# FFN's inner layer with its index on partitions: float32 weights in two row tiles, bias inside gelu, W2 split once per expert

## Time and profile before

| | us |
|---|---|
| median of 3 runs | 789.2 (788.18 to 789.33) |
| the profiled execution's own time | 786.71 |
| its span on the core | 784.9 |
| TensorE busy (95% of the span) | 744.9 |
| ScalarE busy (61%) | 481.9 |
| VectorE busy (55%) | 430.2 |
| GpSimd busy (28%) | 217.7 |

### The profile page before, as it was taken

The page is one execution under the profiler, slowest core; times in us unless marked ns, Lnnn a source line. Parts: engine busy times, 40 slices in busy tenths (PEclk is TensorE's granted clock), DMA queues, the critical chain, the costliest instruction groups (busy, mean ns, idle before and its releaser), DMA issues. The chain is left out here.

```text
span 784.9 us, 12562 instructions
## 1 busy us (share of the span) xinstructions
PE 744.9 (95%) x4313; PEld 478.2 (61%) x4313; DVE 430.2 (55%) x812; ACT 481.9 (61%) x665; POOL 217.7 (28%) x309
## 2 busy tenths in 40 slices
PE   7999999999999999999999999999999856799996
PEld 5778888887777887623333323323574444689895
DVE  4888777729966764084432202202357724668885
ACT  4432222446222325799999999999657333568884
POOL 6344444314533331230000000000002544534442
PEclk9999999999999999999999999999999788989999
DMA  8231111101124524115726409500354777542100
GB/s 242 47 69 41 54 53 53 54 1 39 42 81 161 147 41 58 25 24 112 132 103 88 80 1 232 82 10 1 123 180 163 176 199 213 137 134 65 45 19 6
DMA packets 56575, 69.38 MB, mean 88 GB/s; under 512 B 16946, under 2 KB 45018, under 8 KB 56520
## 3 DMA queue, kind: packets, MB, share of 16 engines
q1 hardware_dynamic: 49184, 62.32, 31.7%
q0 software_dynamic: 2576, 5.25, 2.3%
q10 hardware_dynamic: 4760, 1.08, 0.7%
HBM read 50.01 MB, written 14.55 MB: 82 GB/s over the span
## 5 line engine op out<-in xcount | busy, mean ns | idle before, releaser
L876 ACT ACTIVATE pexp<-psum 128x1024 f32<-128x1024 f32 x256 | 236.5, 1135 | 2.7 <-PE psum L1778 2.6
L863 ACT ACTIVATE hid<-psum,b_col 128x512 f32<-128x512 f32 x96 | 66.1, 689 | 162.7 <-PE psum L1686 124.5
L1791 PE MATMUL psum<-pexp,v_ones 128*32 128x512 f32 x1024 | 136.2, 604 | 0.4 <-ACT pexp L876 0.4
L1778 PEld LDWEIGHTS psum<-q_stack,k_stack 48*128 48x128 f32 x512 | 44.0, 183 | 114.7 <-ACT pexp L876 103.5
L1110 DVE SCALAR_TENSOR_TENSOR hl<-hid,scale_col,hh 128x341 fp32r<-128x341 f32 x192 | 104.7, 586 | 3.4
L1778 PE MATMUL psum<-q_stack,k_stack 48*128 48x512 f32 x512 | 106.1, 471 | 0.0
L1258 DVE TENSOR_SCALAR hh<-hid,scale_col 128x341 fp32r<-128x341 f32 x192 | 71.1, 412 | 57.4 <-ACT hid L863 40.2
L1384 DVE COPY yT<-psum 128x512 f32<-128x512 f32 x16 | 11.1, 691 | 123.5 <-PE psum L1791 123.5
L1686 PE MATMUL psum<-hh,w2h 128*128 128x512 f32 x192 | 76.4, 398 | 1.8 <-DVE hl L1110 1.8
L1686 PE MATMUL psum<-x_hi,w1h 128*128 128x512 f32 x192 | 77.1, 402 | 0.5 <-DVE x_lo L1124 0.5
L1686 PE MATMUL psum<-hh,w2l 128*128 128x512 f32 x192 | 75.0, 391 | 0.0
(11 more groups left out here) (270 smaller groups left out, 1241.6 us busy)
## 6 DMA issues: line engine op xcount, KB each, us to landing
raw<-in_L_cond_ew SPq DMA_DIRECT2D x32, 256.0 KB, 3.0
parts_d<-parts SPq DMA_DIRECT2D x8, 1024.0 KB, 4.1
w_raw<-in_L_ffn_W SPq DMA_DIRECT2D x8, 1024.0 KB, 8.4
w_all<-in_L_ffn_W SPq DMA_DIRECT2D x8, 1024.0 KB, 9.1
q_stack<-parts_d SPq DMA_DIRECT2D x48, 128.0 KB, 4.4
k_stack<-parts_d SPq DMA_DIRECT2D x48, 128.0 KB, 7.0
raw<-in_L_cond_sw SPq DMA_DIRECT2D x16, 256.0 KB, 3.4
t_all<-fold_hi SPq DMA_DIRECT2D x16, 256.0 KB, 3.8
```

The source lines that it names most:

```text
L863: act.activation(hid[k % 4][:], bank(k % 4), ACT.Gelu_apprx_tanh, bias=b1_col[:, bass.ds(4 * q + k // 2, 1)]).then_inc(gelu_done, 1)
L876: act.activation(pexp[mt % 2][:, 2 * j:2 * j + 2, 512 * h:512 * h + 512], psum[:, 2 * r:2 * r + 2, :], ACT.Exp, scale=D ** -0.5)\
L1778: ins = pe.matmul(psum[:, 2 * r + lane, :], k_stack[i][rows, j, mt * P:(mt + 1) * P], q_stack[i][rows, j, 512 * h:512 * h + 512], start=Tr ...
L1791: ins = pe.matmul(psum[VW * j:VW * j + VW, 6 + h, :], v_ones[i][:, mt, j, :], pexp[mt % 2][:, j, 512 * h:512 * h + 512], start=(mt == 0), ...
```

```diff
+FOLDS = [("fold", 0), ("bias", 0), ("fold", 1), ("fold", 2), ("bias", 2), ("fold", 3), ("fold", 4), ("fold", 5),
+         ("bias", 4), ("fold", 6), ("bias", 6), ("fold", 7)]
...
-            for k in range(FIRST_FOLDS - 2):
-                move_fold(k)
-                if k % 3 == 2:
-                    load_w2(k // 3 + 1)
+            load_w2(1)
+            load_w2(2)
             sp.wait_ge(rows_stored, 16 * 2 * NB)
             for i in range(XS):
                 sp.wait_ge(xs_in[i], 16)
             load_w2(3)
...
+            sp.wait_ge(folded, FIRST_FOLDS + 1)
+            for e in range(4, RE):
+                load_w2(e)
...
+            def w2_lo_part(e):
+                pool.wait_ge(w2_high, e + 1)
+                pool.tensor_tensor(w2_lo[:, RE - 1 - e, :], w2_all[:, RE - 1 - e, :],
+                                   w2_hi[:, RE - 1 - e, :].bitcast(F32), ALU.subtract).then_inc(w2_odd, 1)
...
+            def w2_hi_part(e):
+                act.wait_ge(w2_in[e], 16)
...
+                act.copy(w2_hi[:, RE - 1 - e, :], w2_all[:, RE - 1 - e, :]).then_inc(w2_high, 1)
...
+            def gelu_tile(s, place):
                 i = s % 2
                 act.wait_ge(up_done, s + 1)
+                after(act, fh_split, 2 * s - 2)
+                for f in range(FC):
+                    ins = act.activation(fh[i][:, f * P:(f + 1) * P], psum[:, 2 * i + f // 4, f % 4 * P:f % 4 * P + P],
+                                         ACT.Gelu,
+                                         bias=b_col[:, bass.ds(place, 1), f:f + 1].rearrange("p e f -> p (e f)"))
+                    if f % 4 == 3:
+                        ins.then_inc(fh_out, 1)
...
+            for s in range(TILES):
+                if s + 1 < TILES:
+                    gelu_tile(s + 1, place_of_expert(act, s + 1))
+                if s + 2 < RE:
+                    w2_hi_part(s + 2)
+                if FIRST_FOLDS + s < len(FOLDS):
+                    copy_fold(FIRST_FOLDS + s)
+                if s in (1, 3):
+                    copy_bias(2 + s // 2)
...
+            def copy_weights(s, place):
...
+                dve.tensor_copy(t_now[s % 2][:], t_all[:, bass.ds(place, 1), :].rearrange("p e n -> p (e n)"))\
+                    .then_inc(t_copied, 1)
...
+            def split_hidden(s, h):
+                i, f = s % 2, slice(4 * h, 4 * h + 4)
+                raw = fh[i][:, 512 * h:512 * h + 512].rearrange("p (f n) -> p f n", n=P)
+                dve.wait_ge(fh_out, 2 * s + h + 1)
+                after(dve, down_done, s - 1)
+                dve.tensor_copy(fh_hi[i][:, f, :], raw).then_inc(fh_high, 1)
+                dve.wait_ge(fh_high, 2 * s + h + 1)
+                dve.tensor_tensor(fh_lo[i][:, f, :], raw, fh_hi[i][:, f, :].bitcast(F32), ALU.subtract)\
+                    .then_inc(fh_split, 1)
...
             for s in range(TILES):
                 if s + 2 < TILES:
-                    x_lo_part(s + 2)
+                    copy_weights(s + 2, place_of_expert(dve, s + 2))
+                    copy_states(s + 2)
                 if s + 1 < TILES:
...
+                    for h in range(2):
+                        split_hidden(s + 1, h)
+                if s % 2 == 0 and s + 2 < RE:
+                    w2_lo_part(s + 2)
                 dve.wait_ge(xs_in[s % XS], 16 * (s // XS + 1))
                 o_tile(s)
...
+            def up(s):
+                pe.wait_ge(t_copied, s + 1)
+                pe.wait_ge(yT_copied, s + 1)
+                after(pe, fh_out, 2 * s - 2)
+                for f in range(4):
+                    for h in range(2):
+                        ins = pe.matmul(psum[:, 2 * (s % 2) + h, f * P:(f + 1) * P],
+                                        t_now[s % 2][half[h], f * P:(f + 1) * P], yT_s[s % 2][half[h], :],
+                                        start=True, stop=True)
+                ins.then_inc(up_done, 1)
...
             for s in range(TILES):
                 if s + 2 < TILES:
-                    place = place_of_expert(pe, s + 2)
-                down(s, 0)
+                    places.append(place_of_expert(pe, s + 2))
+                    turn_x(s + 2)
+                down(s, places[s])
                 if s + 2 < TILES:
-                    turn_x(s + 2)
+                    up(s + 2)
                 if FIRST_FOLDS + s < len(FOLDS):
                     fold(FIRST_FOLDS + s)
-                if s + 1 < TILES:
-                    turn_h(s + 1, 0)
-                down(s, 1)
-                if s + 1 < TILES:
-                    turn_h(s + 1, 1)
-                if s + 2 < TILES:
-                    up(s + 2, place)
+                if s in (1, 3):
+                    turn_bias(2 + s // 2)
```

More of the change, by code:

```diff
@@ L102, in layer_kernel @@
         v_tm = sb("v_tm", [P, TT, C], F32)
-        w_hi = sb("w_hi", [P, 4, 1024], F32R, [split_at])
-        w_lo = sb("w_lo", [P, 4, 1024], F32R, [split_at + 16384])
+        at = [split_at]
+        fh_hi = [sb(f"fh_hi{i}", [P, FC, P], F32R, at) for i in range(2)]
+        fh_lo = [sb(f"fh_lo{i}", [P, FC, P], F32R, at) for i in range(2)]
         fo = [sb(f"fo_{i}", [P, C], F32, [cursor[0] + 4 * C * i]) for i in range(2)]
@@ L217, in layer_kernel @@
         w2_all = sb("w2_all", [P, RE, FC * C], F32, [top])
-        t_all = sb("t_all", [P, RE, 2, 2, 512], F32R, [top + RE * UNIT])
-        W1_UNIT = (15, 1, 11, 2, 3, 10, 9, 8)
+        w2_lo = sb("w2_lo", [P, RE, FC * C], F32R, [top])
+        w2_hi = sb("w2_hi", [P, RE, FC * C], F32R, [top + RE * UNIT])
+        W1_UNIT = (15, 1, 11, 14, 2, 3, 9, 8)
         w1_raw = [sb(f"w1_raw{e}", [P, CK, FF], F32, [top + W1_UNIT[e] * UNIT]) for e in range(RE)]
-        y_rows = sb("y_rows", [P, NB, LT, 2, N], F32, [top + 4 * UNIT])
+        lane_hot = sb("lane_hot", [P, TT, P], F32R, [top + 12 * UNIT])
+        tile_hot = sb("tile_hot", [P, TT, 3, TW], F32R, [top + 13 * UNIT])
+        y_rows = sb("y_rows", [P, NB, LT, 2, N], F32, [top + 10 * UNIT])
         at = [stage]
@@ L238, in layer_kernel @@
         at = [split_at + 16384]
-        rt = [sb(f"rt_{i}", [P, TT, RE], F32, at) for i in range(9)]
+        rt = [sb(f"rt_{i}", [P, TT, RE], F32, at) for i in range(3)]
         onehot = sb("onehot", [P, RE, TT], F32, at)
@@ L252, in layer_kernel @@
         prob_lo = sb("prob_lo", [P, TT], F32, at)
-        assert at[0] <= split_at + 16384 + 3 * 4 * L
-        at = [stage]
+        assert at[0] <= split_at + 16384 + 2 * 4 * L
+        t_all = sb("t_all", [P, RE, 512], F32, [stage])
+        at = [conv_at]
         xs = [sb(f"xs_{i}", [P, ROW], F32, at) for i in range(XS)]
[L256 to L265, removed]
+        t_now = [sb(f"t_now{i}", [P, 512], F32, at) for i in range(2)]
+        yT_s = [sb(f"yT_s{i}", [P, P], F32, at) for i in range(2)]
+        bias_rows = sb("bias_rows", [P, 512], F32, at)
+        fh = [sb(f"fh_{i}", [P, FF], F32, [split_at + 16384 + (2 + i) * 4 * L]) for i in range(2)]
         assert at[0] <= top
@@ L286, in fold_bank @@
         def fold_bank(k):
-            return 2 * (k % 2) if k >= FIRST_FOLDS else (0, 1, 6)[k % 3]
+            return 4 + k % 2 if k >= FIRST_FOLDS else (0, 1, 6)[k % 3]
         def rows_bank(n):
             return bank(4 - n)
-        def moves(k):
-            return 16 * sum(8 if FOLDS[j][0] == "bias" else 4 for j in range(k % 2, k + 1, 2))
         parts_d = nc.dram_tensor("parts_d", [NB, 4, 2, P, L], F32).ap()
@@ L391, in layer_kernel @@
         fold_out = sem("fold_out")
-        fold_high = sem("fold_high")
-        fold_split = sem("fold_split")
-        fold_moved = [sem(f"fold_moved{i}") for i in range(2)]
+        bias_turned = sem("bias_turned")
+        bias_out = sem("bias_out")
         rows_turned = sem("rows_turned")
@@ L415, in layer_kernel @@
         xs_turned = sem("xs_turned")
-        x_hi_out = sem("x_hi_out")
-        x_lo_out = sem("x_lo_out")
+        yT_copied = sem("yT_copied")
+        t_copied = sem("t_copied")
         up_done = sem("up_done")
-        w2_hi = sem("w2_hi")
-        w2_split = sem("w2_split")
-        w2_used = sem("w2_used")
+        w2_high = sem("w2_high")
+        w2_even = sem("w2_even")
+        w2_odd = sem("w2_odd")
         fh_out = sem("fh_out")
-        fh_turned = sem("fh_turned")
-        fhT_hi_out = sem("fhT_hi_out")
-        fhT_lo_out = sem("fhT_lo_out")
+        fh_high = sem("fh_high")
+        fh_split = sem("fh_split")
+        down_done = sem("down_done")
         fo_out = sem("fo_out")
@@ L457, in layer_kernel @@
         LATE = len(late_consts)
[L459 to L463, removed]
         def out_bank(s):
@@ L612, in _ @@
             sp.wait_ge(av_done, LT * 2 * GROUPS)
-            load_w1(3)
-            load_w1(4)
+            for e in range(3, 6):
+                load_w1(e)
             load_w2(0)
@@ L617, in _ @@
             sp.wait_ge(ctxT_out, TT // 2)
-            load_w1(5)
+            load_w1(6)
             store_x2(1)
-            load_w1(6)
             load_w1(7)
```

(217 more changed lines are left out.)

38 lines of the change are left out of this document (9 added, 29 removed).

## The result

The changed kernel took 760.35 us (758.98 to 761.8, 4 runs) against 788.69 us of the kernel before (786.12 to 789.33, 4 runs): a ratio of 0.9647, 95% interval 0.9618 to 0.9676. It is 28.3 us faster. The profiled executions have spans of 784.9 us before and 758.8 us after, 26.1 us apart.

A forecast was written before the change was run, and what follows sets the result against it. The prediction took stalls to bound the routed FFN's first five tiles and TensorE the 17 after. Gains of 12 us in each, 24 in all, took 789 to 765 us, between 747 and 784.

The forecast's parts named there:

- Steady tiles: Routed FFN, 17 tiles after tile 5's output: some 0.7 us saved per tile, 4.3 us left, 12 us in all.
- TensorE is the limit there: Routed FFN after tile 5: a tile takes 5.0 us and TensorE is busy without a gap.
- that splitting: Steady tiles: ScalarE and VectorE lose the splitting of W2 and stay below TensorE; no gain of its own was given.
- Eight turns: Steady tiles: the eight turns of the hidden tile go, 0.94 us per tile, from four weight loads in 0.47 us.
- The new inner product: Steady tiles: eight float32 matmuls of 128 columns, 0.85 us paired or 1.7 us one after another, against 0.92; half the pairing expected.
- First stretch: Routed FFN, outputs of tile 0 to tile 5, 46.2 us before: 12 us expected back.
- 21 us of stalls: Tiles 0 to 5: five tiles at 5.0 us would be 25 us of the 46.2, so 21 us are stalls.
- gathers that meet less traffic: Tiles 0 to 5: without matrices travelling through DMAs, first gathers meet less traffic; part of the 12 us back.
- tiles that don't wait for the moves: Tiles 0 to 5: tiles need not wait for DMAs carrying matrices into their rows; part of the 12 us back.
- W2's parts of whole experts fall into these tiles: Tiles 0 to 5: W2's parts land there on ScalarE, VectorE and GpSimd; named against the gain, without its own size.
- The way to a slower kernel: Routed FFN: gathers end last, a tile takes 5.3 us, first stretch gains nothing, about 795 us; slower given 0.10.

## Why the prediction was right, and which of its steps were not

**The main cause.** The largest part of the 28 us came from no longer carrying the folded matrices into their rows by DMA. With these DMAs and the waits for them left out, and all else kept, the kernel before fell from 787.89 to 767.65 us, a ratio of 0.9754 (0.9713 to 0.9796). They held GpSimd: it waited 29.4 us in all for them between 600 and 700 us, and it issues the gathers of the tiles' rows behind its splits of the folds, in the same order. TensorE stood 13.2 us for gathered rows there, and 1.7 us without the moves. In the changed kernel the first gather is issued at 621.70 instead of 627.78 us, the first tile ends 7.0 us earlier, and tiles 0 to 5 take 38.2 us instead of 46.2. How the cost divides among the transfers, SyncE's issues (eight for a bias, 0.63 us apart, begun only after a later fold of TensorE), the waits and TensorE's clock is not shown; the granted clock between the outputs of tiles 0 and 5 was 0.85 before and 1.00 without the moves. The second part, 11.1 us in the 17 tiles after that, came from the turns and from W2's splitting together: taken from the kernel before one at a time, they gave 3 and 4 us, and together 13.

**Steady tiles: right in size, wrong in its reason.** The forecast took TensorE as the only limit and, for the turns gone less a dearer inner product, had 0.7 us less per tile, 12 us over 17 tiles. A tile went from 5.01 to 4.35 us, 11.1 us in all. The step "TensorE is the limit there" was half of it. With six of the eight turns left out of the kernel before, and W2 still split for every tile, it gained 0.0038 x 788 = 3 us (784.62 us, 4.89 per tile): TensorE then waited for VectorE's low parts of the hidden tile, with VectorE busy 34.93 of 40 us. With W2's splitting cut down for the last 15 tiles and the turns kept, it gained 4 us (784.15 us, 4.76 per tile), and TensorE was full. With both it gained 13 us (773.78 us, 4.20 per tile). And eight idle turns put back into the changed kernel for its last 18 tiles cost 12.5 us and brought the tile back to 5.01. So TensorE's own work before was nearer 4.76 than 5.0 us per tile, and some 0.25 us of the gain per tile (an estimate, 5.01 less 4.76) is time that the splitting of W2 had added. The forecast, which named that splitting only as something that leaves engines below the limit, gave it no part of the price. That its 12 us lie so near 11.1 is in part luck. Had the change taken away six turns alone, the same sum would have been 9 us too high.

The terms of that sum were off too. Eight turns are worth some 0.8 us of an undisturbed tile, where the forecast had 0.94. The new inner product takes 1.09 us of TensorE's order against 0.92. The forecast put it halfway between 0.85 and 1.7 us; that is 1.28, and would have saved 0.58 us per tile and not 0.7. Both bounds came from 0.84 us for a float32 matmul of 512 columns, which is the mean length of overlapping records, two for each matmul, from two folds: four such matmuls took 3.68 us at a granted clock of 0.50 and 1.94 us at 1.00. In the steady tiles the clock is 1.00.

**First stretch: right in direction, mis-sized on both sides.** The forecast had 12 us back between the outputs of tiles 0 and 5, from 21 us of stalls, by gathers that meet less traffic and tiles that don't wait for the moves. There 8.0 us came back. Another 7.0 us came ahead of tile 0's output, for which the forecast had no term, so the sum of 15.0 is near 12 because two misses offset each other in part. Nor were the 21 us all stalls: TensorE was busy 35.38 of the 46.19 us, so it stood for 10.8, and three folds, 7.5 us, one of them at a granted clock of 0.50, lie in the rest. The forecast also had nothing for what the moves did to GpSimd, 29.4 us of waiting between 600 and 700 us, more than it spent on any other wait there. The kernel before without the moves shows 4.8 and 12.8 us gained in the two places, 17.6 in all.

Why tiles 0 to 5 take 38.2 us in the changed kernel against 33.4 there is not shown. One candidate is the step that the forecast named without a price of its own: W2's parts of whole experts fall into these tiles. GpSimd's subtraction of 4.57 us made a cast of VectorE's take 4.78 us. With those subtractions given to VectorE the kernel took 755.09 us, 0.9585 (0.956 to 0.961) of the time before against 0.9647 (0.9618 to 0.9676) for the change as it is, so some 5 us were lost to where they stood. But its profiled execution still has 38.4 us for these tiles, with the granted clock at 0.83 from 640 to 680 us against 0.91 in the changed kernel, and doesn't show in which stretch the 5 us come back.

**The way to a slower kernel did not come, but its mechanism is there.** The fear was that gathers, issued only after an output and needed before the next-but-one down product, would end last. They do so in a few tiles: TensorE stood 2.0 us in two such waits between the outputs of tiles 5 and 22, and undisturbed tiles take 4.25 to 4.28 us where the mean is 4.35. At 657.67 us, while W2 was loading, such a wait was 3.27 us. It cost far less than the turns saved. What the turn's new place, gelu in eight pieces and the copies of the weights cost by themselves was not tested.

## What to carry to other kernels

Before pricing a cut on the engine that is 99% busy, look at what the next engines do in the same window: VectorE at 84% busy, in a fixed order, still held the tile at 4.89 us when TensorE's turns went, against 5.01 before, and one cut without the other gave about a quarter of the gain of both. Follow what an in-order queue holds up behind its waits: the moves and the waits for them cost 20 us here, with the gathers behind them on GpSimd. Work that is moved from every tile into the first few still has to fit there; price it where it lands.

## What the runs showed of the hardware

VectorE's cast of 128x512 float32 from SBUF to SBUF took 0.42 us when GpSimd did not subtract. Begun while GpSimd subtracted two SBUF tiles of 128x2048, it ended 0.28 us after GpSimd's instruction, after 4.78 us; in another tile it took 2.85 us so, and a plain copy of the same size 3.06 us. The Trainium skill's page "SBUF — State Buffer", in "Who interferes with whom", says that VectorE's copies and casts in their two-port mode and GpSimd take one port pair for a whole instruction, and that the second to come blocks until the first is done. The trace agrees: the cast ended 0.28 us after the subtraction, and with the subtractions on VectorE the mean of these casts fell from 783 to 451 ns.

Eight float32 matmuls of 128 columns on 64 rows each stand in the trace as 16 instructions 0.06 us apart, two for each matmul. In two row tiles, at a granted clock of 1.00, they kept TensorE for 1.09 us until its next instruction, about 0.14 us each. Four of 512 columns, a fold, took 1.94 us at that clock and 3.68 us at a granted clock of 0.50.
